# Expert slots of 256 rows, the first product formed turned, with W1 as the stationary operand

### Which function is being tuned?

```python
logits = jnp.einsum('btd,de->bte', x, Wg) + bg          # x is (32, 128, 256), E = 8
top2_vals, top2_idx = jax.lax.top_k(logits, 2)
scores = jax.nn.softmax(top2_vals, axis=-1)
combine = jnp.einsum('btk,btke->bte', scores, jax.nn.one_hot(top2_idx, E, dtype=x.dtype))
h = jnp.einsum('btd,edh->bteh', x, W1) + b1[None, None]  # W1 (8, 256, 1024)
h = jax.nn.gelu(h, approximate=False)
y = jnp.einsum('bteh,ehd->bted', h, W2) + b2[None, None] # W2 (8, 1024, 256)
out = jnp.einsum('bted,bte->btd', y, combine)
return _layer_norm(x + out, gamma, beta)
```

### What was edited?

Slots have 256 rows (39 of them). The first product is formed turned: W1's 128x128 blocks are the stationary operand and the slot's 256 transposed rows move, so that the hidden units lie on the partitions and need no transpose before the second product; ScalarE's gelu adds b1 as a bias per partition as it reads the product. W1 no longer stands in the ring: its high and low part are copied for each slot into one of two fixed buffers, by ACT's queue. b1 and b2 of all experts are loaded once in the attention stage. W2 stays in the ring. PE does the first product of a slot, the input transposes of the next, and the second product of the same slot in two halves of 128 rows. DVE makes the high part of the hidden tile (before: ACT) and the low part, in four quarters. The rows for the tables, padding and routed rows follow the new slot size.

```diff
+SUBS = 2
+TROWS = SUBS * P
+REGION = B * P + TROWS
 ROW = D + 2
-SLOTS = (2 * B * P + E * (P - 1) + E - 2) // P
+SLOTS = (2 * B * P + E * (TROWS - 1) + E - 2) // TROWS
...
-LOADED = 10 * 16
+LOADED = 4 * 16
...
+    def load_first(self, eng, j, row):
+        for n, to in enumerate((self.w1_hi, self.w1_lo)):
+            at = slice(j * WIDE, j * WIDE + WIDE)
+            one = row + n if isinstance(row, int) else eng.snap(row + n)
+            eng.dma_start(to[:, at].bitcast(F32), self.w_split[bass.ds(one, 1), :, :].rearrange("a p n -> p (a n)")).then_inc(self.w1_in[j], 16)
     def load(self, eng, e):
         r = e % RING
         done = e * LOADED
-        eng.dma_start(self.b1[:, r * H:r * H + H], self.b1_src[e:e + 1, :].to_broadcast([P, H])).then_inc(self.came, 16)
-        eng.dma_start(self.b2[:, r * D:r * D + D], self.b2_src[e:e + 1, :].to_broadcast([P, D])).then_inc(self.came, 16)
-        done += 32
-        for n, to in enumerate((self.w1_hi, self.w1_lo, self.w2_hi, self.w2_lo)):
+        for n, to in ((2, self.w2_hi), (3, self.w2_lo)):
...
+        self.w1_row = keep("w1_row", [P, SLOTS], I32)
...
+            weights.load_first(sp, 1, from_table(sp, tables.w1_row, 1, (E - 1) * 4))
...
             def add_rows(s, j):
                 fixed = isinstance(s, int)
-                if not (fixed and s < 1):
-                    pool.wait_ge(added, s * 16)
                 pool.wait_ge(meta_ready, s + 1)
+                if not (fixed and s < 2):
+                    pool.wait_ge(added, s * (16 * SUBS) - 16 * SUBS)
                 if not fixed:
                     carry(pool, cells[:, 6, :])
-                pool.tensor_copy(token[:, j:j + 1], meta[:, bass.ds(s, 1), 1]).then_inc(token_ready, 1)
+                pool.tensor_copy(token[:, j, :], meta[:, bass.ds(s, 1), :, 1].rearrange("p s u -> p (s u)")).then_inc(token_ready, 1)
                 pool.wait_ge(token_ready, s + 1)
-                pool.wait_ge(y_ready, s + 2)
-                if not fixed:
-                    carry(pool, cells[:, 7, :])
-                pool.indirect_dma_start(
-                    out=sum_dram, out_offset=bass.IndirectOffsetOnAxis(ap=token[:, j:j + 1], axis=0),
-                    in_=y[:, j, :], in_offset=None, compute_op=ALU.add).then_inc(added, 16)
-            def weigh_bias(s, j):
-                at = from_table(pool, tables.b2_at, s, (RING - 1) * D)
-                if not (isinstance(s, int) and s < 2):
-                    pool.wait_ge(y_ready, s)
+                for u in range(SUBS):
+                    if not (fixed and s < 1 and u < 1):
+                        pool.wait_ge(added, s * (16 * SUBS) + 16 * u)
+                    pool.wait_ge(y_ready, s * SUBS + u + 2)
+                    if not fixed:
+                        carry(pool, cells[:, 7 + u, :])
+                    pool.indirect_dma_start(
+                        out=sum_dram, out_offset=bass.IndirectOffsetOnAxis(ap=token[:, j, u:u + 1], axis=0),
+                        in_=y[:, j, u, :], in_offset=None, compute_op=ALU.add).then_inc(added, 16)
+            def weigh_bias(s):
+                at = from_table(pool, tables.b2_at, s, (E - 1) * D)
+                pool.wait_ge(y_ready, s * SUBS + 1)
                 pool.wait_ge(meta_ready, s + 1)
-                pool.wait_ge(h_full, 2 * s + 2)
-                pool.tensor_tensor(b2w[:, j, :], b2_all[:, bass.ds(at, D)], meta[:, bass.ds(s, 1), 0].to_broadcast([P, D]),
+                pool.wait_ge(h_full, s * (KH // 2) + KH // 2)
+                pool.tensor_tensor(b2w[:, :, :], b2_all[:, bass.ds(at, D)].unsqueeze(1).to_broadcast([P, SUBS, D]),
+                                   meta[:, bass.ds(s, 1), :, 0].rearrange("p s u -> p (s u)").unsqueeze(2).to_broadcast([P, SUBS, D]),
                                    ALU.mult).then_inc(b2w_ready, 1)
             def step(s, j):
                 fixed = isinstance(s, int)
+                add_rows(s, j)
                 if not (fixed and s == SLOTS - 1):
-                    weigh_bias(s + 1 if fixed else pool.snap(s + 1), 1 - j)
-                add_rows(s, j)
-            weigh_bias(0, 0)
+                    weigh_bias(s + 1 if fixed else pool.snap(s + 1))
...
-                nc.scalar.activation(rT_hi[:, :, :], rt_ps[:, 0:KD, :], ACT.Identity).then_inc(rT_hi_ready, 1)
-            def high_hidden(s):
-                for a in range(2):
-                    act.wait_ge(ht_full, 2 * s + a + 1)
-                    nc.scalar.activation(hT_hi[:, 4 * a:4 * a + 4, :], ht_ps[:, a, :, :], ACT.Identity).then_inc(hT_hi_ready, 1)
+                nc.scalar.activation(rT_hi[:, :, :], rt_ps[:, :, :], ACT.Identity).then_inc(rT_hi_ready, 1)
             def gelu(s):
-                for a in range(2):
-                    act.wait_ge(h_biased, 2 * s + a + 1)
-                    nc.scalar.activation(hid[:, 512 * a:512 * a + 512], hid[:, 512 * a:512 * a + 512], ACT.Gelu).then_inc(h_ready, 1)
+                at = from_table(act, tables.b1_at, s, (E - 1) * KH)
+                for m in range(KH):
+                    if m % 2 == 0:
+                        act.wait_ge(h_full, s * (KH // 2) + m // 2 + 1)
+                    i = nc.scalar.activation(hT[:, m, :], h_ps[:, m, :], ACT.Gelu, bias=b1_all[:, bass.ds(at + m, 1)])
+                    if m % 2 == 1:
+                        i.then_inc(h_ready, 1)
             def keep_meta(s, j):
-                nc.scalar.activation(meta[:, bass.ds(s, 1), :].rearrange("p s n -> p (s n)"), tile[:, j, D:D + 2], ACT.Identity).then_inc(meta_ready, 1)
+                nc.scalar.activation(meta[:, bass.ds(s, 1), :, :].rearrange("p s u n -> p (s u) n"), tile[:, j, :, D:D + 2], ACT.Identity).then_inc(meta_ready, 1)
             def load(s, j):
                 row = from_table(act, tables.x_row, s + 2 if isinstance(s, int) else act.snap(s + 2), E * REGION)
                 act.wait_ge(meta_ready, s + 1)
-                act.dma_start(tile[:, j, :], routed_in[bass.ds(row, P), :]).then_inc(tile_in[j], 16)
+                act.dma_start(tile[:, j, :, :], routed_in[bass.ds(row, TROWS), :].rearrange("(p u) n -> p u n", u=SUBS)).then_inc(tile_in[j], 16)
+            def load_weights(s, j):
+                row = from_table(act, tables.w1_row, s + 2 if isinstance(s, int) else act.snap(s + 2), (E - 1) * 4)
+                weights.load_first(act, j, row)
             def step(s, j, more=True):
@@ -1333,9 +1363,10 @@
                 gelu(s)
                 high_inputs(after)
                 keep_meta(after, 1 - j)
-                high_hidden(s)
                 if more:
                     load(after, 1 - j)
+                if more or s == SLOTS - 3:
+                    load_weights(s, j)
...
-                nc.vector.tensor_tensor(rT_lo[:, :, :], rt_ps[:, 0:KD, :], rT_hi[:, :, :].bitcast(F32), ALU.subtract).then_inc(rT_ready, 1)
-            def low_hidden(s):
-                for a in range(2):
-                    dve.wait_ge(hT_hi_ready, 2 * s + a + 1)
-                    nc.vector.tensor_tensor(hT_lo[:, 4 * a:4 * a + 4, :], ht_ps[:, a, :, :],
-                                            hT_hi[:, 4 * a:4 * a + 4, :].bitcast(F32), ALU.subtract).then_inc(hT_ready, 1)
-            def bias_hidden(s):
-                at = from_table(dve, tables.b1_at, s, (RING - 1) * H)
-                ats = [at + 512 * a for a in range(2)]
-                for a in range(2):
-                    dve.wait_ge(h_full, 2 * s + a + 1)
-                    nc.vector.tensor_tensor(hid[:, 512 * a:512 * a + 512], h_ps[:, a, :], b1_all[:, bass.ds(ats[a], 512)], ALU.add).then_inc(h_biased, 1)
-            def outputs(s, j):
+                nc.vector.tensor_tensor(rT_lo[:, :, :], rt_ps[:, :, :], rT_hi[:, :, :].bitcast(F32), ALU.subtract).then_inc(rT_ready, 1)
+            def halves(s):
+                for q in range(KH // 2):
+                    part = slice(2 * q, 2 * q + 2)
+                    dve.wait_ge(h_ready, s * (KH // 2) + q + 1)
+                    nc.vector.tensor_copy(hT_hi[:, part, :], hT[:, part, :]).then_inc(hT_hi_ready, 1)
+                    dve.wait_ge(hT_hi_ready, s * (KH // 2) + q + 1)
+                    nc.vector.tensor_tensor(hT_lo[:, part, :], hT[:, part, :], hT_hi[:, part, :].bitcast(F32), ALU.subtract).then_inc(hT_ready, 1)
+            def outputs(s, j, u):
                 if not (isinstance(s, int) and s < 2):
-                    dve.wait_ge(added, s * 16 - 16)
+                    dve.wait_ge(added, s * (16 * SUBS) - 16 * SUBS)
                 dve.wait_ge(b2w_ready, s + 1)
-                dve.wait_ge(yo_full, s + 1)
-                nc.vector.scalar_tensor_tensor(out=y[:, j, :], in0=yo_ps[:, 0:D], scalar=meta[:, bass.ds(s, 1), 0], in1=b2w[:, j, :],
+                dve.wait_ge(yo_full, s * SUBS + u + 1)
+                nc.vector.scalar_tensor_tensor(out=y[:, j, u, :], in0=yo_ps[:, u, 0:D], scalar=meta[:, bass.ds(s, 1), u, 0], in1=b2w[:, u, :],
```

(172 more changed lines are left out.)

10 lines of the change are left out of this document (4 added, 6 removed).

### Where does the old version spend its time?

One profiled execution on the slowest core, in us unless ns is written; L12 is line 12 of the kernel. 1 busy time (PEld: TensorE's weight loads), 2 busy tenths in 40 slices (PEclk: granted clock), 3 DMA queues, 4 the chain that ended last, 5 costly groups with the idle time before them and its releaser, 6 DMA issues. The chain is left out here.

```text
span 1169.7 us, 27623 instructions
## 1 busy us (share of the span) xinstructions
PE 1054.1 (90%) x8003; PEld 919.0 (79%) x8004; DVE 683.5 (58%) x1591; ACT 585.9 (50%) x1423; POOL 604.8 (52%) x856
## 2 busy tenths in 40 slices
PE   4999999999999999999924999999999999999920
PEld 3788888888888888888823999998989999999910
DVE  4655666757567666665761555555445555555548
ACT  3766566666666666666512434433334344344314
POOL 1555767686876778767830343443333433434410
PEclk9999999999999999999956999999999999999965
DMA  8324254453524444243465436245545263762243
GB/s 243 136 91 145 75 182 143 145 168 102 183 103 139 166 129 167 77 166 127 141 198 186 116 91 156 36 99 148 164 132 144 41 169 74 182 212 36 34 156 143
DMA packets 97016, 156.28 MB, mean 134 GB/s; under 512 B 12880, under 2 KB 63440, under 8 KB 96976
## 3 DMA queue, kind: packets, MB, share of 16 engines
q1 hardware_dynamic: 73168, 128.36, 33.6%
q0 software_dynamic: 13296, 17.77, 8.4%
q10 hardware_dynamic: 10512, 9.65, 3.0%
HBM read 90.52 MB, written 65.22 MB: 133 GB/s over the span
## 5 line engine op out<-in xcount | busy, mean ns | idle before, releaser
L611 POOL TENSOR_TENSOR probs<-probs,row_rec 128x512 f32<-128x512 f32 x128 | 132.4, 1040 | 120.7 <-DVE row_rec L829 120.6
L1318 ACT ACTIVATE hid<-hid 128x512 f32<-128x512 f32 x142 | 89.8, 632 | 174.1 <-DVE hid L1380 174.1
L695 ACT ACTIVATE probs<-s_ps,neg_max 128x128 f32<-128x128 f32 x512 | 147.2, 386 | 42.9 <-DVE neg_max L892 42.9
L1447 PE MATMUL yo_ps<-w_hi,hT_hi 128*128 x568 | 165.1, 291 | 2.8 <-issue 1.7
L892 DVE TENSOR_REDUCE neg_max<-s_ps 128x4 f32<-128x512 f32 x128 | 82.4, 686 | 143.2 <-PE s_ps L1042 143.0
L1449 PE MATMUL yo_ps<-w_hi,hT_lo 128*128 x568 | 159.5, 281 | 0.0
L1448 PE MATMUL yo_ps<-w_lo,hT_hi 128*128 x568 | 159.2, 280 | 0.0
L207 POOL TENSOR_TENSOR cells<-cells 128x1 f32<-128x1 f32 x194 | 37.7, 194 | 228.0 <-DMA sum_dram<-y,token 105.7
L1313 ACT ACTIVATE hT_hi<-ht_ps 128x512 fp32r<-128x512 f32 x142 | 77.1, 595 | 118.9 <-PE ht_ps L1484 118.9
L1380 DVE TENSOR_TENSOR hid<-h_ps,b_all 128x512 f32<-128x512 f32 x142 | 98.2, 692 | 61.7 <-PE h_ps L1449 44.4
L1275 POOL DMA_INDIRECT sum_dram<-y,token x71 | 113.6, 1600 | 39.0 <-issue 31.6
(11 more groups left out here) (192 smaller groups left out, 2647.6 us busy)
## 6 DMA issues: line engine op xcount, KB each, us to landing
stage<-in_L_ffn_W SPq DMA_DIRECT2D x16, 1024.0 KB, 6.4
w_split<-piece_hi SPq DMA_DIRECT2D x64, 256.0 KB, 2.3
w_split<-piece_lo SPq DMA_DIRECT2D x64, 256.0 KB, 2.4
w_hi<-w_split SPq DMA_DIRECT2D x32, 512.0 KB, 3.4
w_lo<-w_split SPq DMA_DIRECT2D x32, 512.0 KB, 3.9
tile<-routed_in ACTq DMA_DIRECT2D x69, 129.0 KB, 2.1
tokens<-in_x SPq DMA_DIRECT2D x8, 512.0 KB, 3.5
x_bo<-in_x SPq DMA_DIRECT2D x8, 512.0 KB, 3.8
```

The lines of the kernel that those rows point to most:

```text
L611: pool.tensor_tensor(probs[:, m % 2, a, :, :], probs[:, m % 2, a, :, :], row_rec[:, a, :].unsqueeze(2).to_broadcast([P, GB, P]), ALU.mult) ...
L695: last = nc.scalar.activation(probs[:, m % 2, a, b, :], s_ps[:, a, b, :], ACT.Exp, bias=neg_max[:, a, b:b + 1])
L1318: nc.scalar.activation(hid[:, 512 * a:512 * a + 512], hid[:, 512 * a:512 * a + 512], ACT.Gelu).then_inc(h_ready, 1)
L1447: mm(out, a_hi, b_hi, start=start, stop=False)
```

### How long did it take before?

| what | value |
|---|---|
| time, median of 3 runs | 1169.35 us (1168.04 to 1172.87) |
| the profiled execution | 1171.5 us, span 1169.7 us |
| PE busy | 1054.1 us (90%) |
| PEld busy | 919.0 us (79%) |
| DVE busy | 683.5 us (58%) |
| POOL busy | 604.8 us (52%) |
| ACT busy | 585.9 us (50%) |
| DMA | 156.28 MB, mean 134 GB/s |

### What happened to the run time?

The edit cost 5.9% of the run time.

The changed kernel takes 1237.86 us (median of 4 runs, 1233.33 to 1249.17), the one before 1169.98 us beside it: a ratio of 1.0588, with a 95% interval of 1.0544 to 1.0632. It is 68 us slower.

The account below looks back on a forecast made before the run. The prediction took the matmul engine as the expert stage's bound: 475 us before, 465 us after, less 4 us allowed for second product and copies, gave 6 us gained, from 1169 to 1163 us, range 1147 to 1190.

Parts of the forecast that it names:

- PE's work: Expert stage, matmul engine: 96 matmuls at 0.119 us plus 0.5 us, 11.9 us a slot, 465 us for 39.
- the gain: Expert stage: from 475 to 465 us, 10 us less, nearly all from transposes; 6 us after allowances.
- The second product behind the first of the same slot: Last quarter of hidden: 2.1 us plus handovers of about 0.3 against a cover of 2.6 us; it nearly fits.
- The copies: W1 copies per slot take 6.5 of 11.9 us, slow the adds; 0.1 us a slot allowed, second product included.
- The rival named in the prediction: Scattered adds take 6.5 us each under the copies; slot 13.0 us or more, 1201 us in all; chance of slower 0.27.

### Why was the prediction wrong?

The prediction was 1163 us, a gain of 6 us; the kernel took 1237.86 us, a ratio of 1.0588 (1.0544 to 1.0632).

**The main cause.** The kernel copies 2 MB of W1 for every slot, and these copies stretch the indirect adds that run beside them: their median time to landing rose from 3.9 to 6.1 us, and in the trace of the changed kernel the 50 adds with such copies beside them for more than half of their time took 7.3 us on average, the other 28 took 4.0, all together 6.1. Each add waits for the one before it, and a slot has two. Two adds and two handovers on POOL of 0.85 us make 13.9 us, while PE has 12 us of work in a slot. So the adds became the bound of the expert stage, which went from 491 to 551 us (14.1 us for each of 39 slots). Both halves of this were shown: with the copies left out the adds took 3.8 us (median) and the kernel 1165.56 us; with the copies kept, but the adds in two independent series to two sums, it took 1166.43 us, the second sum left out of the result.

**PE's work: right within half a microsecond a slot, the gain too high.** The prediction summed 96 matmuls of 256 columns at 0.119 us and four transposes to 11.9 us a slot. With two series of adds 2431 matmuls ran in the 300 us from 700 to 1000, 12.3 us for each 100. The whole expert stage took 486 us with two series and 491 us before, where the sums had 465 and 475: a gain of 5 us, not 10. Nor does it come from the transposes alone, as was said. 39 slots of 256 rows are 9984 rows, 71 of 128 are 9088, so at 0.119 us the products alone grow from 406 to 446 us; the gain is what some 50 us of transposes less leave over. The kernels without copies and with two series took 1165.56 and 1166.43 us against 1168.42 us of the kernel before beside them, 2 to 3 us less.

**The second product behind the first of the same slot: right.** It was said that gelu and the split of the last quarter would nearly hide behind the transposes and 18 matmuls. With the two series of adds PE waited for the split hidden tile 0.2 us a slot, and its weight loads stood another 0.4 us without a releaser that the profile shows (12.9 us in 32 slots). These are of the size of the rest between 11.9 and 12.3 us; that they are its cause was not tested. A gelu of 256 columns took 0.472 us in the changed kernel, not the 0.37 that was estimated, and DVE's copy 0.45 us on average, not 0.68; the two errors offset each other by luck.

**The copies: the step that failed.** The prediction saw that the copies would occupy the queue more than half the time and slow the adds, and allowed 0.1 us a slot for it and for the second product together, without working it out. A slot took 14.1 us instead of 12.0. With the adds in two series the stage took 486 us instead of 551, so the single series of slowed adds cost about 1.7 us in each of 39 slots. The needed comparison was between two sums: PE's 11.9 us against two adds with their handovers. At the undisturbed 3.9 us that is 2 x (3.9 + 0.85) = 9.5 us and leaves 2.4 us, so a lengthening of 1.2 us an add eats the whole margin. The kernel before had given hints. Its longest wait of POOL for an add was 5.7 us, and in its trace the 32 adds with a refill of weights or biases beside them for more than half of their time took 4.9 us on average, the other 39 took 4.0. Yet it refilled these only when an expert was done, in pieces of 0.5 MB or less that wait for one another.

**The rival named in the prediction was the outcome, at too low a price.** It had the adds at 6.5 us and a slot at 13.0 us, 1201 us in all. The length of an add was nearly right (6.1 us on average). The 13.0 us is twice 6.5 and holds nothing for the handovers: 78 adds in 551 us are 7.1 us each, 14.1 a slot.

**A reading that the waits suggest and that is false.** DVE waited 221 us, in the 400 us from 680 to 1080, for the weighed bias that GpSimd makes behind the adds. With the bias made ahead, in two buffers, the kernel still took 1229.86 us, and DVE waited 224 us for the adds instead. The 8 us between the two medians are not clear of the spread of the runs (1227.64 to 1238.76 and 1233.33 to 1249.17 us).

**The sharing of the DMA engines.** The trace shows the adds on one queue (q0) slowed by the copies on another (q10), although the DMA engines were busy only 67% of the stretch from 900 to 1000 us. The Trainium skill, in "DMA: Bandwidth & Descriptors", section "Queues, rings and completion order", says that a DMA engine takes turns between the queues that have work for it and finishes a whole packet of one before it turns to the next. The trace agrees as far as adds with copies beside them for more than half of their time took 7.3 us on average and the others 4.0; how the packets alternated, and whether the engines or the memory held the adds up, no run here shows.

### What carries over to other kernels?

A series of dependent transfers has a time of its own per round: count its links, add the handovers, and set the sum against the engine that is the bound, with the landing time that transfers will have beside the new traffic, not that of the quiet kernel. Bulk copies that land in time by themselves can still be the cause of a slowdown, through a short transfer whose end something waits for; a mean DMA share well below 100% doesn't rule that out. Where such a wait is found, two independent series can take the delay off the path even when every transfer stays as long as it was; what joining the two sums at the end costs was not measured here.

### What did the runs show of the hardware that was not expected?

The lengthening of the adds did not grow in step with the bytes: with 0, 1 and 2 MB of W1 copied a slot the average of all 78 adds was 3.9, 4.5 and 6.1 us. Two 1 MB copies issued 0.5 us apart are a longer disturbance than one (6.8 and 9.7 us to landing, against 6.0 us for a single one); whether that alone makes the jump was not tested.

Idle time of PE was paid for twice in the changed kernel. After 5.3 us without a matmul, PE's granted clock stood at the lower level for the next 5.7 us, and 27 matmuls took 0.21 instead of 0.12 us each, some 2.5 us. As the adds were the bound, this did not set the end here.
